# Layer 1's attention: V of two heads on the two column halves of TensorE's array, their sums of weights likewise, and V kept without ones between the heads

## The chip, the cores and the metric

One Trainium2 chip, one program on its 8 cores. Each core computes one of the 8 sequences of the batch (2048 tokens of 1024 features) on its own; the cores exchange nothing. The metric is the device time of the slowest core in microseconds, as the median of several executions. Besides the plain timings there is one profiled execution for each kernel; the trace that is read here is that of its slowest core, core 0.

## The reference, cut to what matters

The network has two layers, each with an attention block and a feed-forward block, each followed by a layer norm. The change touches the attention of the second layer (layer 1) alone:

```
qkv = encodings @ attn_W + attn_b
qkv = qkv.reshape(b, n, H, 3 * HS).transpose(0, 2, 1, 3)      # H = 16 heads, HS = 64
q, k, v = jnp.split(qkv, 3, axis=-1)
scores = jnp.einsum('bhki,bhqi->bhkq', k, q) / math.sqrt(HS)
mask = jnp.arange(n)[:, None] <= jnp.arange(n)[None, :]       # causal
scores = jnp.where(mask, scores, jnp.float32(NEG_INF))
prob = jax.nn.softmax(scores, axis=2)                          # over the keys k
combined = jnp.einsum('bhkq,bhkl->bhql', prob, v)
out = combined.transpose(0, 2, 1, 3).reshape(b, n, d)
return out @ out_W + out_b
```

## The kernel before

The program is written per engine: one function for each engine's queue (`pe_program`, `act_program`, `dve_program`, `pool_program`, `sp_program`), and semaphores between them. The order on each engine is the order in which its function is written. Layer 1's attention consists of two stages, and barriers separate the stages: `ends(stage)` drains an engine, and `begin(e, stage)` waits until TensorE, ScalarE and VectorE have all ended the stage ahead.

**Stage qkv.** Q and K are computed first (64 chains of 8 matmuls, L1005 and L1009 evict them). Then come 16 token tiles of V: for each tile, TensorE runs 16 matmuls (L283) and two of one row that add the bias (L287) into two PSUM banks, and VectorE copies the result into SBUF (L1017). Tile tt uses the PSUM pair tt % 2, so TensorE can start tile tt only when VectorE has copied tile tt - 2. V lies in SBUF in groups of 192 columns for a pair of heads: 64 columns of the even head, 64 columns of ones, 64 columns of the odd head. The ones are written by two memsets (L1012), which stand on VectorE ahead of the first copy.

**Stage attn.** A step is (t, qc, kt, q0): head pair t of 8, a block qc of 512 queries, a tile kt of 128 keys, and the first query q0 in the block that this key tile reaches. There are 320 steps, of which 224 have all 512 queries and 32 each have 384, 256 and 128. The 4 last steps of each block cross the diagonal. For each step:

- `scores(n)` on TensorE (L478): two matmuls, one for each head, each with 64 rows (the head's features), on the two row halves of the array, into the two banks of `PSW[n % 2]`. It waits for ScalarE's `exp` of step n - 2.
- `exp` on ScalarE (L655): both heads at once, 1024 elements in each partition when the step is a full one, into `prob(n)`, one of 4 buffers.
- On diagonal steps a triangular mask on GpSimd (L1219).
- `values(n)` on TensorE (L494): two matmuls of 128 rows and 128 columns. For the even head the weights are [V | ones], so its output has V's product in partitions 0 to 63 and the sum of the probabilities in 64 to 127; for the odd head they are [ones | V]. The two go to the two banks of `PSW[2 + u % 2]`, where u = 4 t + qc counts the blocks, and are accumulated over the block's 4, 8, 12 or 16 steps.

TensorE's order is scores(n + 2), values(n), scores(n + 3), values(n + 1) and so on.

When a block u is complete, VectorE moves the two sums onto the partitions of the other operand (L1030 and L1031, 64 partitions each, out of PSUM into `XST`), takes the reciprocal (L1033) and multiplies each head with it (L1037, two instructions of 64 partitions). The first `values` of block u + 2 waits for this, since it uses the same PSUM pair. Blocks of a head pair have 4, 8, 12 and 16 steps, and then the next head pair starts again with 4.

After the stage comes oproj (the output projection), which begins when all three engines have ended attn.

Of the kernel before, what the change touches and what calls it, by code (L numbers as in the profile page):

```python
# [11 lines left out]
ALU = mybir.AluOpType  # L12
# [9 lines left out]
T = 2048  # L22
TT = T // 128
QC = T // 512
CW = 512
# [43 lines left out]
def build_core_program(table, final):  # L69
# [31 lines left out]
    with contextlib.ExitStack() as ctx:  # L101
# [3 lines left out]
        def sig(name, step=1):  # L105
            return Sig(ctx.enter_context(nc.semaphore(name)), name, table, final, step)
# [3 lines left out]
        G3 = BIG[:, 16384:32768]  # L110
        G4 = BIG[:, 32768:49152]
        GV = BIG[:, 49152:49152 + TT * NH * 65]
# [28 lines left out]
        PSW = [ctx.enter_context(nc.psum_tensor(f"ps{i}", [128, 1024], F32)) for i in range(4)]  # L141
        PS = [PSW[i // 2][:, i % 2 * 512:i % 2 * 512 + 512] for i in range(6)]
# [6 lines left out]
        dv = sig("dve_written")  # L149
# [26 lines left out]
        def blk(buf, b, w, c0=0, c1=None, p0=0, p1=128):  # L176
            return buf[p0:p1, b * w + c0:b * w + (w if c1 is None else c1)]
# [3 lines left out]

        def vtile(kt):

            return blk(GV if kt < 8 else G3, kt % 8, 1536)

        def prob(n):

            return G3[:, 12288 + n % 4 * 1024:13312 + n % 4 * 1024].rearrange("p (h c) -> p h c", c=512)
# [84 lines left out]
        def pe_program(h):  # L273
# [21 lines left out]
            for idx, (kind, n) in enumerate(RING):  # L295
# [3 lines left out]
                if kind == "p":  # L299
                    w, tt = WHAT[n // 16], n % 16  # L300
# [9 lines left out]
                elif kind == "ss":  # L310
                    e.wait_ge(dv.at("qpbd"))
                    e.wait_ge(dv.at("kt", QC - 1))
                    for half in range(2):
                        qc = 2 * n + half
                        last = chain([pair[0:16, half * 512:half * 512 + 512]],
                                     [QPBD[:, ft * NH:(ft + 1) * NH] for ft in range(FT)],
                                     [[blk(G4, ft, T, qc * CW, qc * CW + CW)] for ft in range(FT)])
# [34 lines left out]
            for b in range(8):  # L352
                last = h.matmul(KVB[b // 3][:, b % 3 * 130:b % 3 * 130 + 130], BR[0:1, 1056 + b * 128:1184 + b * 128],
                                BR[0:1, b * 130:b * 130 + 130], start=False, stop=(b in (2, 5, 7)))
# [30 lines left out]
            for tc in range(QC):  # L385
                e.wait_ge(ac.at("at", tc))
                for k2 in range(32):
                    n = tc * 32 + k2
# [11 lines left out]
                for k2 in range(32):  # L400
                    e.wait_ge(w2_ld[k2 % 8].at("mlp", tc, k2))
                    for j in range(4):
                        for half in range(2):
                            last = h.matmul(DB[j][half], blk(G3, k2, 512, j * 128, j * 128 + 128),  # L404
                                            blk(WAB, k2 % 8, 1024, half * 512, half * 512 + 512),
                                            start=(k2 == 0), stop=False)
                    if k2 == 0:
                        for j in range(4):
                            for ft in range(FT):
                                tt = tc * 4 + j  # L410
                                last = h.matmul(DB[j][ft // 4][:, ft % 4 * 128:ft % 4 * 128 + 128],
                                                blk(G1, ft, T, tt * 128, tt * 128 + 128), ident[:, :],
                                                start=False, stop=False)
                    if k2 < 31:
                        last.then_inc(*mm.inc("mlp", "down", tc, k2))
                for j in range(4):
                    for half in range(2):
                        last = h.matmul(DB[j][half], ones[0:1, 0:128], BR[0:1, half * 512:half * 512 + 512],
                                        start=False, stop=True)
# [29 lines left out]
            for i in range(64):  # L449
                qk, qc, t = i // 32, i // 8 % 4, i % 8  # L450
# [33 lines left out]
            def values(n):  # L484
                t, qc, kt, q0 = STEPS[n]
                u = t * QC + qc
                if kt >= 4 * qc:
                    e.wait_ge(pl.at("attn", "mask", n))
                else:
                    e.wait_ge(ac.at("attn", "p", n))  # L490
                if kt == 0 and u >= 2:
                    e.wait_ge(dv.at("attn", "out", u - 2))
                for hd in range(2):
                    last = h.matmul(PSW[2 + u % 2][:, hd * 512 + q0:hd * 512 + 512],  # L494
                                    vtile(kt)[:, t * 192 + hd * 64:t * 192 + hd * 64 + 128],
                                    prob(n)[:, hd, q0:512], start=(kt == 0), stop=(kt == 4 * qc + 3))
                last.then_inc(*mm.inc("attn", "v", n))
            scores(0)
            scores(1)
            for n in range(len(STEPS)):  # L500
                if n + 2 < len(STEPS):
                    scores(n + 2)
                values(n)
# [16 lines left out]
            for qc in range(QC):  # L520
                e.wait_ge(dv.at("mix", "mixed", qc))
                for i in range(8):
                    n = qc * 8 + i
# [3 lines left out]
                    if i % 2:  # L527
                        j = i // 2
                        tt = qc * 4 + j
# [5 lines left out]
                for j in range(4):  # L535
                    tt = qc * 4 + j
# [151 lines left out]
        def dve_program(h):  # L688
# [3 lines left out]
            def ends(stage):  # L692
                h.drain().then_inc(*dv_end.inc(stage))

            def after():

                e.wait_ge(dv.now())
# [155 lines left out]
            for tt in range(TT):  # L853
# [4 lines left out]
                                op=ALU.mult).then_inc(*dv.inc("phik", tt))  # L858
# [93 lines left out]
            for tc in range(QC):  # L952
# [7 lines left out]
                for j in range(4):  # L960
                    tt = tc * 4 + j
# [39 lines left out]
            for i in range(64):  # L1001
                qk, qc, t = i // 32, i // 8 % 4, i % 8
# [4 lines left out]
                else:  # L1007
                    e.wait_ge(x2_st.at(TT - 1))
                    h.tensor_scalar(blk(G2, t, T, qc * CW, qc * CW + CW), PS[i % 4][:, :], cols["abk"][:, t:t + 1],  # L1009
                                    None, op0=ALU.add).then_inc(*dv.inc("qkv", "qk", i))  # L1010
            for buf in (GV, G3):
                h.memset(buf[:, 0:8 * 1536].rearrange("p (g c) -> p g c", c=192)[:, :, 64:128], 1.0).then_inc(*dv.inc())  # L1012
            for tt in range(TT):
                e.wait_ge(mm.at("qkv", "v", tt))
                for c in range(2):
                    for hd in range(2):
                        h.tensor_copy(vtile(tt)[:, c * 768:c * 768 + 768].rearrange("p (g c) -> p g c", c=192)  # L1017
                                      [:, :, hd * 128:hd * 128 + 64],
                                      PS[(tt % 2) * 2 + c].rearrange("p (g c) -> p g c", c=128)
                                      [:, :, hd * 64:hd * 64 + 64]).then_inc(*dv.inc("qkv", "v", tt))  # L1020
            ends("qkv")
            begin(e, "attn")

            for u in range(NH // 2 * QC):
                t, qc = divmod(u, QC)
                o = PSW[2 + u % 2]
                s = XST[:, u % 2 * 512:u % 2 * 512 + 512]
                e.wait_ge(mm.at("attn", "v", STEPS.index((t, qc, 4 * qc + 3, 384))))
                after()
                h.tensor_copy(s[0:64, :], o[64:128, 0:512]).then_inc(*dv.inc())  # L1030
                h.tensor_copy(s[64:128, :], o[0:64, 512:1024]).then_inc(*dv.inc())  # L1031
                after()
                h.reciprocal(s, s).then_inc(*dv.inc())  # L1033
                after()
                for hd in range(2):
                    base = hd * 64
                    h.tensor_tensor(blk(G4, t, T, qc * CW, qc * CW + CW, base, base + 64),  # L1037
                                    o[base:base + 64, hd * 512:hd * 512 + 512], s[base:base + 64, :], op=ALU.mult
                                    ).then_inc(*dv.inc("attn", "out", u))
            ends("attn")  # L1040
            begin(e, "oproj")
            for i, v in enumerate(("mu_r", "mu_k")):
# [27 lines left out]
            for qc in range(QC):  # L1070
# [10 lines left out]
                for j in range(4):  # L1081
                    tt = qc * 4 + j
# [344 lines left out]
```

## Time and profile before

| | us |
|---|---|
| median of 3 runs | 2409.92 (2409.46 to 2410.15) |
| span of the profiled execution, slowest core | 2392.6 |
| spans of the 8 cores in it | 2362.6 to 2392.6 |
| VectorE, TensorE, ScalarE busy in it | 1632.3, 2019.9, 710.1 |
| first scores to last V matmul of attn, core 0 | 1760.5 to 2083.1 |

The span runs from the first to the last instruction of the core. The plain timing is 17.3 us longer, with what lies around the program. Only 322.6 us of the span are the stage whose inner loop is changed, and about 63 us more are the V part of the stage before it.

### The profile page before, as it was taken

The page shows a single profiled execution, that of the slowest core. Times are in us where ns is not written, and L with a number is a line of the kernel's source. Part 1 is how long each engine was busy: PE and PEld are TensorE (multiplying, and loading weights), DVE is VectorE, ACT ScalarE, POOL GpSimd, SP SyncE. Part 2 cuts the span into 40 slices and gives each one's busy share as a digit, 9 for nine tenths or more (in the row PEclk, how much of TensorE's full clock was granted, in tenths as well). Part 3 has the DMA queues.
Part 4 walks back from the last instruction along what each step waited for, and adds up shares of the span by engine and source line. Part 5 has one row for each costly group of instructions (what it writes and reads, how often), then busy time and mean ns, then how long its engine had stood idle before and what let it go on. Part 6 is the DMA issues. An engine that isn't in the chain of part 4 may idle for free.

```text
span 2392.6 us, 28502 instructions; the slowest of 8 cores (2362.6 to 2392.6 us)
## 1 busy us (share of the span) xinstructions
PE 2019.9 (84%) x9468; PEld 843.1 (35%) x9468; DVE 1632.3 (68%) x2446; ACT 710.1 (30%) x971; POOL 397.7 (17%) x529
## 2 busy tenths in 40 slices
PE   5867898799598999578999999879988888798787
PEld 1322333344243444234444444334322222233333
DVE  3658888475888888658888888734445666546665
ACT  1442322470211203011221122100047888623222
POOL 5222134013332323200000000100022222210000
PEclk9998898899798999889999999989999999899889
DMA  9995247739244454973122121490020000091001
GB/s 152 156 132 88 62 106 167 159 58 250 89 150 145 129 172 100 241 158 84 42 42 43 43 37 39 74 184 1 1 36 1 1 1 1 2 178 33 36 36 71
DMA packets 279791, 209.25 MB, mean 87 GB/s; under 512 B 224224, under 2 KB 228576, under 8 KB 278112
## 3 DMA queue, kind: packets, MB, share of 16 engines
q1 hardware_dynamic: 241632, 104.63, 20.3%
q0 software_dynamic: 38016, 102.80, 20.2%
q8 instruction: 79, 1.29, 0.2%
q14 instruction: 64, 0.52, 0.1%
HBM read 174.36 MB, written 38.27 MB: 89 GB/s over the span
## 4 chain that ended last, share of the span: by engine, by line
PE 37%; DVE 32%; DMA 8%; issue 8%; ACT 7%; SPq 5%; POOL 2%; DVEq 1%; POOLq 0%; ACTq 0%
PE ps L283 31%; ACT BIG L655 6%; DMA BIG<-BIG 4%; DVE BST L748 4%; SPq L1260 3%; PE ps L494 3%; DVE QG L716 2%; DVE QSC L737 2%; DVE BIG L1059 2%; SPq L1235 1%; DMA XST<-w_up 1%; PE ps L478 1%; DVE QSC L939 1%; DVE QG L931 1%; DVE QSC L726 1%
## 5 line engine op out<-in xcount | busy, mean ns | idle before, releaser
L283 PE MATMUL ps<-BIG 128*128 128x512 f16 x5568 | 1261.4, 387 | 231.2 <-DVE BIG L966 40.1
L283 PEld LDWEIGHTS ps<-BIG 128*128 128x128 f16 x5568 | 545.6, 100 | 925.3 <-issue 345.5
L655 ACT ACTIVATE BIG<-ps 128x1024 f16<-128x1024 f32 (+1 forms) x320 | 261.9, 932 | 57.8 <-PE ps L478 57.4
L404 PE MATMUL ps<-BIG 128*128 128x512 f16 x1024 | 233.5, 390 | 38.4 <-DMA BIG<-w2scr 33.8
L494 PE MATMUL ps<-BIG 128*128 128x512 f16 (+3 forms) x640 | 182.2, 368 | 36.2 <-POOL BIG L1219 18.0
L1126 POOL TENSOR_TENSOR bct<-QSC,QG 128x1024 f16<-128x1024 f16 (+1 forms) x57 | 112.1, 1967 | 469.9 <-DVE QSC L737 455.3
L622 ACT ACTIVATE BIG<-ps,consts_f_s 128x512 f16<-128x512 f32 x128 | 87.5, 687 | 339.2 <-PE ps L283 338.6
L283 PE MATMUL ps<-BIG,KVN 128*128 128x512 f16 (+1 forms) x768 | 161.2, 370 | 22.5 <-DVE bct L988 21.5
L404 PEld LDWEIGHTS ps<-BIG 128*128 128x128 f16 x1024 | 101.0, 100 | 169.1 <-issue 58.8
L748 DVE BATCH_NORM_STATS2 BST<-ps 128x6 f32<-128x512 f32 x128 | 82.9, 690 | 74.7 <-PE ps L287 69.4
L478 PE MATMUL ps<-BIG 64*128 64x512 f16 (+3 forms) x640 | 119.2, 364 | 14.1 <-ACT BIG L655 11.7
L1219 POOL TENSOR_TENSOR BIG<-BIG,consts_b_s 128x256 f16<-128x256 f16 x128 | 84.3, 670 | 232.9 <-ACT BIG L655 231.8
L283 PEld LDWEIGHTS ps<-BIG,KVN 128*128 128x128 f16 x768 | 75.3, 99 | 108.9 <-issue 37.1
L553 ACT ACTIVATE BST<-BST,EPSC 128x1 f32<-128x1 f32 x96 | 28.1, 293 | 287.0 <-DVE BST L769 209.2
L1033 DVE RECIPROCAL XST<-XST 128x512 f32<-128x512 f32 x32 | 107.3, 3353 | 3.3
L1030 DVE COPY XST<-ps 64x512 f32<-64x512 f32 x32 | 22.2, 693 | 125.0 <-PE ps L494 124.2
L478 PEld LDWEIGHTS ps<-BIG 64*128 64x128 f16 x640 | 36.4, 93 | 144.9 <-issue 144.9
L1136 POOL DMA_DIRECT2D BIG<-awq x8 | 4.4, 584 | 491.5 <-PE ps L283 491.5
L494 PEld LDWEIGHTS ps<-BIG 128*128 128x128 f16 x640 | 37.9, 98 | 105.4 <-issue 103.1
L553 ACT ACT_TABLE_LOAD x22 | 28.2, 1283 | 139.9 <-DVE BST L750 139.9
L641 ACT ACTIVATE XST<-ps 128x512 f16<-128x512 f32 x32 | 19.1, 597 | 147.4 <-PE ps L283 147.3
L716 DVE TENSOR_REDUCE QG<-ROT 128x64 f32<-128x1024 f32 (+1 forms) x33 | 39.2, 1187 | 32.9 <-DMA ROT<-w_down 15.3
(178 smaller groups left out, 2083.5 us busy)
## 6 DMA issues: line engine op xcount, KB each, us to landing
BIG<-w2scr SPq DMA_DIRECT2D x128, 256.0 KB, 4.2
wgoA<-bct POOLq DMA_DIRECT2D x33, 256.0 KB, 2.7
w2scr<-W POOLq DMA_DIRECT2D x32, 256.0 KB, 5.7
BIG<-W POOLq DMA_DIRECT2D x8, 1024.0 KB, 32.8
y<-BIG SPq DMA_DIRECT2D x16, 512.0 KB, 2.7
XST<-w_gate POOLq DMA_DIRECT2D x12, 512.0 KB, 10.5
XST<-w_up POOLq DMA_DIRECT2D x11, 512.0 KB, 6.0
ROT<-w_up POOLq DMA_DIRECT2D x11, 512.0 KB, 4.8
```

The lines of the kernel that those rows point to most:

```text
L283: last = h.matmul(bank, lhs[j], rhs[j][b], start=(j == 0), stop=(j == n - 1 and extra is None))
L404: last = h.matmul(DB[j][half], blk(G3, k2, 512, j * 128, j * 128 + 128), blk(WAB, k2 % 8, 1024, half * 512, half * 512 + 512), start=(k2 = ...
L478: last = h.matmul(PSW[n % 2][:, hd * 512 + q0:hd * 512 + 512], blk(G2, t, T, kt * 128, kt * 128 + 128, hd * 64, hd * 64 + 64), blk(G1, t, ...
L494: last = h.matmul(PSW[2 + u % 2][:, hd * 512 + q0:hd * 512 + 512], vtile(kt)[:, t * 192 + hd * 64:t * 192 + hd * 64 + 128], prob(n)[:, hd, ...
L622: h.activation(blk(G3, k2, 512), PSW[0 if tc else 3][:, k2 % 2 * 512:k2 % 2 * 512 + 512], AF.Gelu, bias=cols["b1"][:, k2:k2 + 1]).then_inc ...
L655: h.activation(prob(n)[:, :, q0:512], PSW[n % 2][:, :].rearrange("p (h c) -> p h c", c=512)[:, :, q0:512], AF.Exp).then_inc(*ac.inc("attn" ...
L716: h.tensor_reduce(QG[:, 0:ng], grp(x), axis=AX.X, op=ALU.max, apply_absolute_value=True).then_inc(*dv.inc())
L748: h.bn_stats(BST[:, b + 6 * i:b + 6 * i + 6], src[:, i * 512:i * 512 + 512]).then_inc(*dv.inc())
L1033: h.reciprocal(s, s).then_inc(*dv.inc())
L1126: h.tensor_tensor(result_of(k)[:, 0:w].rearrange("p (g c) -> p g c", c=16), QSC[:, 2048:2048 + w].rearrange("p (g c) -> p g c", c=16), QG[ ...
L1219: h.tensor_tensor(p, p, cs["trimask"][:, :].unsqueeze(1).broadcast_to([128, 2, 128]), op=ALU.mult).then_inc(*pl.inc("attn", "mask", n))
L1260: h.dma_start_transpose(out=gate_up(c, up), in_=dram["wgoA"][r0:r0 + w, :]).then_inc(*ft_ld[c].inc("ffn"))
```

## The change

Three things are changed together.

1. V lies in SBUF as it comes, 1024 columns for each of the 16 token tiles, all in `GV`. Ones are 64 columns at the start of `G3`, written by one small memset.
2. `values(n)` issues four matmuls of 128 rows and 64 columns where there were two of 128 columns. The first two are V of the even head into partitions 0 to 63 and V of the odd head into partitions 64 to 127 of one bank; the other two have the ones as their weights and put the sums of the two heads on the same partitions of the next bank. In the built program the four carry a tile size of 128 rows by 64 columns, at column position 0, 64, 0, 64. The moving data are the same as before, but each head's probabilities are now streamed twice.
3. On VectorE the sums are now on the right partitions, so the block's end is one reciprocal that reads PSUM and one multiplication, both of 128 partitions. In the qkv stage V is copied with two instructions of 512 columns for each token tile in place of four of 256.

```diff
         def vtile(kt):
-            return blk(GV if kt < 8 else G3, kt % 8, 1536)
+            return blk(GV, kt, 1024)
...
+                o = PSW[2 + u % 2]
                 for hd in range(2):
-                    last = h.matmul(PSW[2 + u % 2][:, hd * 512 + q0:hd * 512 + 512],
-                                    vtile(kt)[:, t * 192 + hd * 64:t * 192 + hd * 64 + 128],
-                                    prob(n)[:, hd, q0:512], start=(kt == 0), stop=(kt == 4 * qc + 3))
+                    h.matmul(o[hd * 64:hd * 64 + 64, q0:512], vtile(kt)[:, t * 128 + hd * 64:t * 128 + hd * 64 + 64],
+                             prob(n)[:, hd, q0:512], start=(kt == 0), stop=(kt == 4 * qc + 3))
+                for hd in range(2):
+                    last = h.matmul(o[hd * 64:hd * 64 + 64, 512 + q0:1024], G3[:, 0:64], prob(n)[:, hd, q0:512],
+                                    start=(kt == 0), stop=(kt == 4 * qc + 3))
                 last.then_inc(*mm.inc("attn", "v", n))
...
-            for buf in (GV, G3):
-                h.memset(buf[:, 0:8 * 1536].rearrange("p (g c) -> p g c", c=192)[:, :, 64:128], 1.0).then_inc(*dv.inc())
+            h.memset(G3[:, 0:64], 1.0).then_inc(*dv.inc())
             for tt in range(TT):
                 e.wait_ge(mm.at("qkv", "v", tt))
                 for c in range(2):
-                    for hd in range(2):
-                        h.tensor_copy(vtile(tt)[:, c * 768:c * 768 + 768].rearrange("p (g c) -> p g c", c=192)
-                                      [:, :, hd * 128:hd * 128 + 64],
-                                      PS[(tt % 2) * 2 + c].rearrange("p (g c) -> p g c", c=128)
-                                      [:, :, hd * 64:hd * 64 + 64]).then_inc(*dv.inc("qkv", "v", tt))
+                    h.tensor_copy(vtile(tt)[:, c * 512:c * 512 + 512], PS[(tt % 2) * 2 + c]
+                                  ).then_inc(*dv.inc("qkv", "v", tt))
...
-                h.tensor_copy(s[0:64, :], o[64:128, 0:512]).then_inc(*dv.inc())
-                h.tensor_copy(s[64:128, :], o[0:64, 512:1024]).then_inc(*dv.inc())
-                after()
-                h.reciprocal(s, s).then_inc(*dv.inc())
-                after()
-                for hd in range(2):
-                    base = hd * 64
-                    h.tensor_tensor(blk(G4, t, T, qc * CW, qc * CW + CW, base, base + 64),
-                                    o[base:base + 64, hd * 512:hd * 512 + 512], s[base:base + 64, :], op=ALU.mult
-                                    ).then_inc(*dv.inc("attn", "out", u))
+                h.reciprocal(s, o[:, 512:1024]).then_inc(*dv.inc())
+                after()
+                h.tensor_tensor(blk(G4, t, T, qc * CW, qc * CW + CW), o[:, 0:512], s, op=ALU.mult
+                                ).then_inc(*dv.inc("attn", "out", u))
```

On TensorE, these are the rows of the first steps of the attn stage in the kernel before. A row is a line of the kernel, the operation, what it writes and reads, its output's partitions by its columns, and how many stand together.

```order
L494 MATMUL ps<-BIG 128x512 x2
L478 MATMUL ps<-BIG 128x128 x2
L494 MATMUL ps<-BIG 128x384 x2
L478 MATMUL ps<-BIG 128x512 x2
L494 MATMUL ps<-BIG 128x256 x2
```

The same place in the changed kernel, where L478 is scores as before, L495 is V and L498 the sums:

```order
L495 MATMUL ps<-BIG 64x512 x2
L498 MATMUL ps<-BIG 64x512 x2
L478 MATMUL ps<-BIG 128x128 x2
L495 MATMUL ps<-BIG 64x384 x2
L498 MATMUL ps<-BIG 64x384 x2
L478 MATMUL ps<-BIG 128x512 x2
L495 MATMUL ps<-BIG 64x256 x2
L498 MATMUL ps<-BIG 64x256 x2
```

No matmul has moved past another; each pair of 128 output partitions has become two pairs of 64, so 640 matmuls are added.

On VectorE, the rows from the last evictions of K to the second block of attn, in the kernel before:

```order
L1009 TENSOR_SCALAR BIG<-ps,consts_f_s 128x512 x32
L1012 MEMSET BIG 128x64x64 x2
L1017 CAST BIG<-ps 128x4x64 x64
L1030 COPY XST<-ps 64x512
L1031 COPY XST<-ps 64x512
L1033 RECIPROCAL XST<-XST 128x512
L1037 TENSOR_TENSOR BIG<-ps,XST 64x512 x2
```

And in the changed kernel, down to the second block's end:

```order
L1012 TENSOR_SCALAR BIG<-ps,consts_f_s 128x512 x32
L1014 MEMSET BIG 128x64
L1018 CAST BIG<-ps 128x512 x32
L1029 RECIPROCAL XST<-ps 128x512
L1031 TENSOR_TENSOR BIG<-ps,XST 128x512
L1029 RECIPROCAL XST<-ps 128x512
L1031 TENSOR_TENSOR BIG<-ps,XST 128x512
```

The two large memsets ahead of V's copies have become a small one, and the end of a block has gone from five instructions to two.

## Rows read from the trace of the kernel before

**Rows 1.** The page's first line: the span of the slowest core.

```profile
span 2392.6 us, 28502 instructions; the slowest of 8 cores (2362.6 to 2392.6 us)
```

**Rows 2.** Windows in attn: busy us (instructions) by engine; PEclk 1.00 is 2.4 GHz.

```profile
core 0: us, PE busy (x) PEld busy (x) DVE busy (x) ACT busy (x) POOL busy (x), PEclk, DMA share, GB/s
...
1772.00:2083.50 311.50, 267.72 (x1256) 72.87 (x1256) 188.14 (x155) 256.44 (x314) 81.60 (x124) 0.95 0.01 2
...
1850.36:1853.77 3.41, 3.16 (x9) 0.61 (x10) 3.17 (x4) 1.02 (x1) 0.00 (x0) 0.50 0.00 0
```

**Rows 3.** Timeline of ScalarE in attn: start us, us together, operation, count.

```profile
1828.47 13.21 ACT L655 ACTIVATE BIG<-ps 128x1024 f16<-128x1024 f32 x15 [0.37 <-PE ps L478]
```

**Rows 4.** Timeline of TensorE over a full step, same columns.

```profile
1900.60 0.39 PE L478 MATMUL ps<-BIG 64*128 64x512 f16 x2
1900.92 0.61 PE L494 MATMUL ps<-BIG 128*128 128x512 f16 x2
1901.52 0.39 PE L478 MATMUL ps<-BIG 64*128 64x512 f16 x2
```

**Rows 5.** Timeline at V's first tiles in stage qkv, with TensorE and VectorE.

```profile
1694.90 3.47 DVE L1012 MEMSET BIG<- 128x4096 f16 x1 [0.80 <-PE ps L287]
...
1697.61 0.60 PE L287 MATMUL ps<-BR,ones 1*128 1x512 f16 x2
1698.29 2.67 DVE L1017 CAST BIG<-ps 128x256 f16<-128x256 f32 x8
...
1699.79 5.30 PE L283 MATMUL ps<-BIG 128*128 128x512 f16 x16 [1.57 <-DVE BIG L1017]
...
1705.02 0.60 PE L287 MATMUL ps<-BR,ones 1*128 1x512 f16 x2
...
1705.55 3.63 PE L283 MATMUL ps<-BIG 128*128 128x512 f16 x16
```

**Rows 6.** Who waited for whom in attn: us, times, longest us.

```profile
PE ps L494 <- POOL BIG L1219: 18.0, 30, 2.7
PE ps L494 <- DVE BIG L1037: 16.4, 7, 2.7
```

**Rows 7.** Timeline at the change from head pair 1 to 2.

```profile
1843.64 0.27 PE L494 MATMUL ps<-BIG 128*128 128x128 f16 x2
1844.09 0.69 DVE L1030 COPY XST<-ps 64x512 f32<-64x512 f32 x1 [8.21 <-PE ps L494]
...
1847.92 0.39 PE L478 MATMUL ps<-BIG 64*128 64x512 f16 x2 [0.31 <-ACT BIG L655]
1849.06 1.41 DVE L1037 TENSOR_TENSOR BIG<-ps,XST 64x512 f16<-64x512 f32 x2
...
1850.61 1.01 PE L494 MATMUL ps<-BIG 128*128 128x512 f16 x2 [2.30 <-DVE BIG L1037]
...
1853.60 0.67 PE L494 MATMUL ps<-BIG 128*128 128x512 f16 x2
```

**Rows 8.** Groups in attn by shape: count, busy us, mean ns, idle before.

```profile
L1033 DVE RECIPROCAL XST<-XST 128x512 f32<-128x512 f32 x32 | 107.3, 3353 | 3.3
...
L494 PEld LDWEIGHTS ps<-BIG 128*128 128x128 f16 x640 | 37.9, 98 | 105.4 <-issue 103.1
...
L1030 DVE COPY XST<-ps 64x512 f32<-64x512 f32 x32 | 22.2, 693 | 125.0 <-PE ps L494 124.2
```

**Rows 9.** Timeline: the first V pair of attn, and VectorE at its end.

```profile
1766.54 1.01 PE L494 MATMUL ps<-BIG 128*128 128x512 f16 x2 [2.66 <-POOL BIG L1219]
...
2083.35 0.69 DVE L1030 COPY XST<-ps 64x512 f32<-64x512 f32 x1 [8.21 <-PE ps L494]
...
2088.31 1.41 DVE L1037 TENSOR_TENSOR BIG<-ps,XST 64x512 f16<-64x512 f32 x2
```

**Rows 10.** Timeline in layer 0: weights of 16 columns, loads (PEld) and matmuls.

```profile
272.14 3.77 PEld L283 LDWEIGHTS ps<-BIG,QPBD 128*16 128x16 f16 x19 [0.42 <-issue]
272.15 4.05 PE L283 MATMUL ps<-BIG,QPBD 128*16 128x512 f16 x18
```

## The prediction

> **What bounds the kernel now.** I read the span first [rows 1], then the windows of the stage, and see three engines with much work in attn: in 311.5 us TensorE is busy for 267.7, ScalarE for 256.4 and VectorE for 188.1 [rows 2]. Such shares don't say who sets the pace, so I went to the timeline. From 1828.47 ScalarE runs 15 `exp` back to back for 13.21 us with no idle time between them [rows 3]: in the inside of a block ScalarE is the bound. A full step takes 0.92 us there, from the scores pair at 1900.60 to the next at 1901.52 [rows 4].
>
> TensorE is only a little below it. From the start of a scores pair to the start of the V pair is 0.32 us, and from there to the next scores 0.60 [rows 4]. The second could be shorter: the pair of bias matmuls in the V stage, also 512 columns each and also followed by a change of the array's mode, lets the next chain start after 0.53 us (1705.02 to 1705.55) [rows 5]. TensorE's own need in a full step is thus about 0.32 + 0.53 = 0.85 us, 0.06 us under ScalarE's 0.92. This 0.06 is the number on which the change turns.
>
> The list of waits shows two long ones that TensorE's V matmuls have: 18.0 us for GpSimd's mask in 30 diagonal steps, which the change leaves, and 16.4 us in 7 places for VectorE's end of a block [rows 6]. The 7 are the changes of head pair. There a block of 16 steps is followed by one of only 4, and VectorE hasn't finished the long one when TensorE wants its PSUM pair back.
>
> **The change part by part.**
>
> *The V stage.* The second memset, begun at 1694.90, runs 3.47 us; the copies of tile 0 start only behind it at 1698.29, and TensorE, done with its second tile's bias pair at 1698.2, waits 1.57 us for them [rows 5]. Without the memsets tile 0 is copied while tile 1 is computed, and this wait is gone. The chain behind it takes 5.30 us where the next one takes 3.63 [rows 5]; so the wait has a slow stretch after it. I count both: 1.57 + 1.67 = 3.2 us. The copies themselves change from four to two for each tile, and are hidden behind 4 us of matmuls but for the last one; 512 columns out of PSUM take 0.69 us [rows 8], so two take 1.38 where eight of the old ones take 2.67, four 1.34 [rows 5]. Nothing.
>
> *The change of head pair.* Now the last V pair starts at 1843.64, VectorE starts at 1844.09 and is done at 1849.06 + 1.41 = 1850.47; TensorE goes on at 1850.61 after 2.30 us [rows 7]. VectorE's new work is a reciprocal of 3.35 us [rows 8], a gap of 0.11 as now, and one multiplication of 0.70 (half of 1.41) [rows 7]. That ends at 1844.09 + 4.16 = 1848.25. TensorE wants the bank behind its scores of 1847.92, that is 0.32 later, at 1848.24. The wait falls to nothing, though with nothing to spare. All 7 give 16.4 us [rows 6]. The unknown is a reciprocal that reads PSUM: at least 3.35 us as on SBUF, at most 3.35 + 0.69, a whole pass over the same elements out of PSUM [rows 8]. The upper end leaves 7 x 0.69 = 4.8 us of wait. I take the lower, since the multiplication, which reads PSUM too, costs the same as the copy.
>
> *The clock behind it.* After the wait the matmuls are slow: from the V pair at 1850.61 to the one two steps on at 1853.60 are 2.99 us [rows 7], where 2 x 0.92 would do, so 1.15 us are lost. The granted clock is 0.50 from 1850.36 to 1853.77, the 1.2 GHz level [rows 2]. 7 x 1.15 = 8 us; I count 7, since low activity around the diagonal could leave one of them. The lower bound is nothing.
>
> *The end of the stage.* VectorE's chain runs from 2083.35 to 2088.31 + 1.41 = 2089.72, that is 6.37 us [rows 9], with TensorE idle and oproj waiting. With 4.16 it gives 2.2 us.
>
> *The four matmuls.* Everything depends on this. A full step's V part had two matmuls of 512 columns, one after the other. It now has four. If the two on different column halves run at once, as the two on different row halves do, the array is occupied as long as before. Those: the scores pair, 2 x 512 columns, is followed by V after 0.32 us, while a V pair needs 0.53 and the chain with weights of 16 columns runs at (4.05 - 0.38) / 17 = 0.216 us for each matmul [rows 4, 5, 10]. Two in a row would take 0.43 and the change of mode 0.1; 0.32 fits only two at once. No row shows column halves. Bounds: at best no change; at worst all four in a row, 0.43 us more. I take them as concurrent.
>
> The page "TensorE: Matmul & The Clock Gate" of the Trainium skill, section on packing small matmuls, says that tiles on different column groups run at the same time and gives 2.38 times the speed for three of them; by that the V part would stay at its 0.53 us and the stage at ScalarE's pace.
>
> *The loads.* There are four weight loads for two. In the steady state a load costs nothing visible: with weights of 16 columns the load of the next goes on under the current matmul, still at 0.216 us each [rows 10]. But the first load behind a change of mode can't hide, and each half has its own. Nearest rows: nothing (rows 10) to the whole 98 ns of a load [rows 8] twice, 0.19 us in a step. I take 0.03, inside the 0.06 of slack, and 1 us for the whole stage for steps where the slack is used already.
>
> Sum against the profiled execution: 2392.6 - 3.2 - 16.4 - 7 - 2.2 + 1 = 2364.8, a gain of 27.8. The median lies 17.3 above the span, which nothing here changes: 2409.9 - 27.8 = 2382.
>
> **The rivals.** What an extra time e in a full step costs is 224 x (e - 0.06) us, since 224 steps have all 512 columns.
>
> 1. *The column halves don't run at once* (the change then ends slower). TensorE becomes the bound. With 2400 columns in a microsecond and two changes of mode of 0.11: a full step is 5 x 0.213 + 0.22 = 1.29 us, and 1.02, 0.75 and 0.49 for the narrower ones, together 224 x 1.29 + 32 x 2.26 = 361 us, and about 10 of the 18.0 us for the mask stay. So 371 where now 316.4 us lie between the first V pair (1766.54) and the last (0.45 us ahead of VectorE's 2083.35, as 1843.64 is of 1844.09) [rows 7, 9]: 55 more, less 3.2 and 2.2: +49, 2459. For it: no row shows two column tiles at once. Against it: the row halves do it. It decides from e = 0.06 + 27.8 / 224 = 0.18 us on, less than half of its 0.43.
>
> 2. *The loads come into the open*, e between 0.06 and 0.18. The gain shrinks; half-way, at 0.12, by 13 us: 2396. The page "TensorEngine Tiling (Array Packing)" of the Trainium skill, under restrictions, says that column tiling disables the fast weight load, and the page on TensorE gives columns / 1.2 ns for a load, 53 ns for 64 columns. No row here shows it. Both loads in the open would make e 0.107 and the time 2393.
>
> 3. *The wait at the head pairs takes another form*: VectorE's reciprocal is slower on PSUM, and the clock still falls. 16.4 becomes 11.6, 7 becomes 0: 2394.
>
> 4. *The changes of mode cost more* between row halves and column halves than between row halves and the full array (0.11 now). Two in each step; from 0.09 us more each it decides against the change: 2410 and above.
>
> **How the numbers follow.** Concurrent and cheap: 0.48, 2382, with a range of its own of 2376 (the extra 1 us not needed, the clock's 8 us all returned, some more at oproj's start, which is also at 1.2 GHz) to 2390. Rival 1: 0.27, 2450 to 2475. Rival 2: 0.15, 2384 to 2410. Rival 3: 0.05. Rival 4: 0.05. A range of 8 in 10 has to take in rivals 2 and 3 and reach into rival 1: 2376 to 2464. Faster by over 0.2% (4.8 us, about what a measurement of this kernel can tell from no change): 0.47 + 0.14 + 0.05 = 0.66. Within 0.2%: 0.04. Slower: 0.30.
>
> **What would show it.** In the timeline of attn, L495 and L498 together from the start of V to the next scores: 0.53 to 0.60 us, and 0.92 for a step if the halves run at once; 0.96 and 1.3 if not. In the list of waits, "PE ps L495 <- DVE" gone or below 2 us. ScalarE's runs of `exp` without idle time as now; if instead it waits for L478 in every step, TensorE has become the bound. The end of the stage: VectorE 4.2 us. The V stage: no 5.30 in its third chain. The prediction is wrong above all if the two halves are issued together and stream one after the other, or if a row half must be drained at more cost before a column half may load.

## The result

| | before | changed |
|---|---|---|
| median of the plain runs, us | 2409.92 | 2378.66 |
| ratio changed to before, 95% interval | | 0.986 (0.983 to 0.989) |
| span of the profiled execution, slowest core, us | 2392.6 | 2375.0 |

The changed kernel is 31.3 us faster by the medians, and 24 to 37 us by a later set of runs on another occasion (0.9873, interval 0.9846 to 0.9900; it is run e8 below). The forecast was 2382, from a gain of 27.8. Executions in which the cores of a die ran at a lower clock (here one of each kernel, 2568 us before and 2556 changed) stand in the medians, but are left out of the ratios.

The two spans differ by 17.6 us only. They should not be compared alone. The 17.3 us between the median before (2409.92) and its profiled span (2392.6) aren't what lies around the program, as I had written: wherever the spans of the cores are on record with the time, the time is 1.5 to 1.6 us above the slowest core's span. The profiled execution of the kernel before was one of its quick ones. And the stretch ahead of V's first tile, in layer 0 and the feed-forward, ends at 1672 to 1694 us on the 8 cores of the one profile and at 1680 to 1702 on those of the other, though nothing in it was changed. The stages in question repeat much better, so I read these on all 8 cores (mean, lowest and highest core):

| us | V's tiles, from the first bias pair to the first scores | attn, from the first scores to VectorE's last multiplication | from there to the end |
|---|---|---|---|
| before | 66.8 (65.3 to 67.0) | 328.7 (326.7 to 330.1) | 301.7 |
| changed | 63.6 (63.6 to 63.6) | 304.3 (304.1 to 304.6) | 302.7 |

3.2 and 24.4 us, together 27.6. The spread of attn before, from 326.7 to 330.1, goes with the clock: behind the first 11 us of the stage the core with 326.7 spends 20.5 us at the lower of the two levels, and the two cores with about 330 spend 34.1 us there. In the changed kernel no core spends any there, and all 8 agree within 0.5 us.

**The profile after.** The first line of the page, and then the window of attn (the columns are in the first row; the clock is the seventh number, 1.00 is 2.4 GHz):

```profile
span 2375.0 us, 29621 instructions; the slowest of 8 cores (2346.9 to 2375.0 us)
```

```profile
core 1: us, PE busy (x) PEld busy (x) DVE busy (x) ACT busy (x) POOL busy (x), PEclk, DMA share, GB/s
...
1777.00:2065.00 288.00, 259.73 (x1884) 81.95 (x1882) 124.32 (x62) 254.17 (x314) 81.50 (x124) 1.00 0.02 4
```

Against [rows 2] VectorE has a third less to do, and the granted clock is 1.00 in place of 0.95. ScalarE's runs of `exp` without idle time are what they were, 15 in 13.22 us against 13.21 [rows 3]:

```profile
1829.86 13.22 ACT L658 ACTIVATE BIG<-ps 128x1024 f16<-128x1024 f32 x15 [0.38 <-PE ps L478]
```

The timeline of TensorE over a full step, which answers to [rows 4]; L495 is V and L498 the sums:

```profile
1905.20 0.39 PE L478 MATMUL ps<-BIG 64*128 64x512 f16 x2
1905.52 0.41 PE L495 MATMUL ps<-BIG 128*64 128x512 f16 x2
1905.76 0.38 PE L498 MATMUL ps<-BIG 128*64 128x512 f16 x2
1906.12 0.39 PE L478 MATMUL ps<-BIG 64*128 64x512 f16 x2
```

Two matmuls of 512 columns on different column halves take 0.41 us together from the first start to the last end; two in a row took 0.61 [rows 4]. The second pair starts 0.24 us after the first. So the halves run at once, and from V to the next scores are 0.60 us, as before. The loads of the weights, as groups in attn (count, busy us, mean ns; the last number is idle time), where 128 columns took 98 ns [rows 8]:

```profile
L498 PEld LDWEIGHTS ps<-BIG 128*64 128x64 f16 x638 | 37.6, 109 | 0.0
L495 PEld LDWEIGHTS ps<-BIG 128*64 128x64 f16 x638 | 37.1, 106 | 87.2 <-issue 85.0
```

The V stage, which answers to [rows 5]. The memset of 64 columns takes 0.11 us, tile 0 is copied while tile 1 is computed, and the third chain (1706.43) starts right behind the bias pair and takes 3.63 us:

```profile
1698.07 0.11 DVE L1014 MEMSET BIG<- 128x64 f16 x1
...
1701.80 0.60 PE L287 MATMUL ps<-BR,ones 1*128 1x512 f16 x2
...
1702.51 1.29 DVE L1018 CAST BIG<-ps 128x512 f16<-128x512 f32 x2 [4.32 <-PE ps L287]
...
1705.89 0.60 PE L287 MATMUL ps<-BR,ones 1*128 1x512 f16 x2
...
1706.43 3.63 PE L283 MATMUL ps<-BIG 128*128 128x512 f16 x16
```

The waits in attn (who waited for whom: us, times, longest), which answer to [rows 6]:

```profile
ACT BIG L658 <- PE ps L478: 37.4, 65, 3.5
PE ps L495 <- POOL BIG L1212: 20.3, 33, 2.8
...
PE ps L495 <- DVE BIG L1031: 0.4, 1, 0.4
```

The 16.4 us in 7 places for VectorE have become 0.4 in one. The mask's wait, on the other hand, is 20.3 us in 33 places, where it was 18.0 in 30. The change from head pair 1 to 2, which answers to [rows 7]:

```profile
1845.06 0.25 PE L495 MATMUL ps<-BIG 128*64 128x128 f16 x2
...
1845.54 3.36 DVE L1029 RECIPROCAL XST<-ps 128x512 f32<-128x512 f32 x1 [10.48 <-PE ps L498]
...
1849.00 0.69 DVE L1031 TENSOR_TENSOR BIG<-ps,XST 128x512 f16<-128x512 f32 x1
...
1849.39 0.39 PE L478 MATMUL ps<-BIG 64*128 64x512 f16 x2 [0.29 <-ACT BIG L658]
...
1849.84 0.41 PE L495 MATMUL ps<-BIG 128*64 128x512 f16 x2
...
1850.71 0.41 PE L495 MATMUL ps<-BIG 128*64 128x512 f16 x2
```

VectorE ends at 1849.69, and TensorE starts the new block's V 0.45 us behind its scores, where 0.32 is the least: of the 2.30 us about 0.1 remains, too little for the list of waits. It is the same at 6 of the 7 changes, and 0.5 at the last. The next V pair follows after 0.87 us, so the slow stretch is gone too. The reciprocal that reads PSUM takes 3.36 us where the one on SBUF took 3.35 [rows 8]. And the end of the stage, which answers to [rows 9]:

```profile
2065.58 3.36 DVE L1029 RECIPROCAL XST<-ps 128x512 f32<-128x512 f32 x1 [10.48 <-PE ps L498]
2069.04 0.69 DVE L1031 TENSOR_TENSOR BIG<-ps,XST 128x512 f16<-128x512 f32 x1
```

4.15 us against 6.37.

### The profile page after: what moved, and what is told of

The parts are those of the page before. It is cut to its first block, busy times and chain, and to the rows that moved or that the text cites. A ratio compares the mean times of both kernels' runs of the same rounds, so it can differ in the third digit from the quotient of the medians.

```text
span 2375.0 us, 29621 instructions; the slowest of 8 cores (2346.9 to 2375.0 us)
## 1 busy us (share of the span) xinstructions
PE 2029.0 (85%) x10108; PEld 857.0 (36%) x10108; DVE 1559.0 (66%) x2317; ACT 707.5 (30%) x971; POOL 397.8 (17%) x529
## 4 chain that ended last, share of the span: by engine, by line
PE 38%; DVE 30%; ACT 8%; issue 8%; DMA 6%; SPq 6%; POOL 3%; DVEq 1%; POOLq 0%; ACTq 0%
PE ps L283 33%; ACT BIG L658 7%; DVE BST L751 4%; SPq L1253 3%; DVE QG L719 2%; DVE QSC L740 2%; SPq L1228 2%; DVE BIG L1052 2%; PE ps L495 1%; DVE QSC L942 1%; DVE QG L934 1%; DMA XST<-w_up 1%; DVE QSC L729 1%; DVE QSC L732 1%; DVE XST L734 1%
## 5 line engine op out<-in xcount | busy, mean ns | idle before, releaser
L283 PEld LDWEIGHTS ps<-BIG 128*128 128x128 f16 x5568 | 547.9, 100 | 913.1 <-issue 368.9
L658 ACT ACTIVATE BIG<-ps 128x1024 f16<-128x1024 f32 (+1 forms) x320 | 259.5, 937 | 37.5 <-PE ps L478 37.4
L1029 DVE RECIPROCAL XST<-ps 128x512 f32<-128x512 f32 x32 | 107.5, 3358 | 171.2 <-PE ps L498 170.5
L283 PE MATMUL ps<-BIG,KVN 128*128 128x512 f16 (+1 forms) x768 | 169.2, 384 | 20.0 <-DVE bct L991 19.1
L404 PEld LDWEIGHTS ps<-BIG 128*128 128x128 f16 x1024 | 100.7, 100 | 178.8 <-issue 67.8
L495 PE MATMUL ps<-BIG 128*64 128x512 f16 (+3 forms) x640 | 120.7, 371 | 21.8 <-POOL BIG L1212 20.3
L478 PE MATMUL ps<-BIG 64*128 64x512 f16 (+3 forms) x640 | 115.9, 353 | 13.3 <-ACT BIG L658 11.2
L498 PE MATMUL ps<-BIG 128*64 128x512 f16 (+3 forms) x640 | 114.9, 350 | 0.0
L478 PEld LDWEIGHTS ps<-BIG 64*128 64x128 f16 x640 | 36.4, 93 | 130.2 <-issue 130.2
L495 PEld LDWEIGHTS ps<-BIG 128*64 128x64 f16 x640 | 37.2, 106 | 87.9 <-issue 85.8
L719 DVE TENSOR_REDUCE QG<-XST 128x64 f32<-128x1024 f32 (+1 forms) x35 | 41.6, 1189 | 39.7 <-DMA XST<-w_down 24.5
```

What stands on the lines that cost most here:

```text
L283: last = h.matmul(bank, lhs[j], rhs[j][b], start=(j == 0), stop=(j == n - 1 and extra is None))
L478: last = h.matmul(PSW[n % 2][:, hd * 512 + q0:hd * 512 + 512], blk(G2, t, T, kt * 128, kt * 128 + 128, hd * 64, hd * 64 + 64), blk(G1, t, ...
L495: h.matmul(o[hd * 64:hd * 64 + 64, q0:512], vtile(kt)[:, t * 128 + hd * 64:t * 128 + hd * 64 + 64], prob(n)[:, hd, q0:512], start=(kt == 0 ...
L498: last = h.matmul(o[hd * 64:hd * 64 + 64, 512 + q0:1024], G3[:, 0:64], prob(n)[:, hd, q0:512], start=(kt == 0), stop=(kt == 4 * qc + 3))
L658: h.activation(prob(n)[:, :, q0:512], PSW[n % 2][:, :].rearrange("p (h c) -> p h c", c=512)[:, :, q0:512], AF.Exp).then_inc(*ac.inc("attn" ...
L719: h.tensor_reduce(QG[:, 0:ng], grp(x), axis=AX.X, op=ALU.max, apply_absolute_value=True).then_inc(*dv.inc())
```

## The experiments

All were made from one of the two kernels. The stage lengths that are given are read as in the table above. In all of them, as in the kernels, the time outside the stages varies by some us from profile to profile, so the stages carry the verdicts, and the ratios stand beside them.

**e4: the old block end with the new matmuls.**

```diff
-                h.reciprocal(s, o[:, 512:1024]).then_inc(*dv.inc())
+                h.tensor_copy(s[0:64, :], o[0:64, 512:1024]).then_inc(*dv.inc())
+                h.tensor_copy(s[64:128, :], o[64:128, 512:1024]).then_inc(*dv.inc())
+                after()
+                h.reciprocal(s, s).then_inc(*dv.inc())
                 after()
-                h.tensor_tensor(blk(G4, t, T, qc * CW, qc * CW + CW), o[:, 0:512], s, op=ALU.mult
-                                ).then_inc(*dv.inc("attn", "out", u))
+                for b0 in (0, 64):
+                    h.tensor_tensor(blk(G4, t, T, qc * CW, qc * CW + CW, b0, b0 + 64), o[b0:b0 + 64, 0:512],
+                                    s[b0:b0 + 64, :], op=ALU.mult).then_inc(*dv.inc("attn", "out", u))
```

> The changed kernel with the old length of VectorE's work at a block's end: two copies of 64 partitions, the reciprocal on SBUF, and two multiplications of 64 partitions. TensorE's matmuls and the memset stay as in the changed kernel. If the gain is VectorE's earlier release of the PSUM pair, nearly all of it goes away: 16.4 us of waits in 7 places, about 7 us of slow clock behind them and 2.2 us at the end of the stage, so about 25 us above the changed kernel, 2404, and the granted clock falls again at each change of head pair. The rival, that the matmuls of 64 columns are themselves quicker or the dense V helps, predicts at most a few us above the changed kernel.

Measured: attn 330.3 us (327.1 to 332.7), 26.0 above the changed kernel; V's tiles 63.6 as in it. The ratio to before is 0.9991 (0.9958 to 1.0023). The wait is back in the list, and in the timeline the V pair that waited for VectorE:

```profile
PE ps L495 <- DVE BIG L1035: 15.9, 7, 2.3
```

```profile
1847.33 0.41 PE L495 MATMUL ps<-BIG 128*64 128x512 f16 x2 [2.27 <-DVE BIG L1035]
...
1848.41 0.64 PE L495 MATMUL ps<-BIG 128*64 128x512 f16 x2
...
1849.94 0.64 PE L495 MATMUL ps<-BIG 128*64 128x512 f16 x2
```

The window behind it shows the low clock (0.71, a mean of 0.5 and 1.0):

```profile
1849.00:1853.00 4.00, 3.92 (x24) 0.87 (x20) 3.86 (x3) 2.99 (x4) 1.18 (x2) 0.71 0.00 0
```

So VectorE's block end is the whole gain of attn. 15.5 of the 26.0 are the wait (15.9 against 0.4), 2.2 the end of the stage, and 8.3 are left for the slow matmuls behind the waits. A low clock follows all 7 waits on the core shown, but only 5 to 7 of them on the others.

**e5: the old matmuls with the new block end.** The sums aren't copied into `XST` here; it is filled with ones once, before the first block, and the reciprocal reads it there.

```diff
+            h.memset(XST[:, :], 1.0).then_inc(*dv.inc())
...
-                h.tensor_copy(s[0:64, :], o[64:128, 0:512]).then_inc(*dv.inc())
-                h.tensor_copy(s[64:128, :], o[0:64, 512:1024]).then_inc(*dv.inc())
-                after()
                 h.reciprocal(s, s).then_inc(*dv.inc())
                 after()
-                for hd in range(2):
-                    base = hd * 64
-                    h.tensor_tensor(blk(G4, t, T, qc * CW, qc * CW + CW, base, base + 64),
-                                    o[base:base + 64, hd * 512:hd * 512 + 512], s[base:base + 64, :], op=ALU.mult
-                                    ).then_inc(*dv.inc("attn", "out", u))
+                h.tensor_tensor(blk(G4, t, T, qc * CW, qc * CW + CW), o[:, 0:512], s, op=ALU.mult
+                                ).then_inc(*dv.inc("attn", "out", u))
```

> The kernel before with its two matmuls of 128 columns, its ones between the heads and its two large memsets, but with VectorE's work at a block's end cut to one reciprocal and one multiplication of 128 partitions. The output is not normalised and lacks V of the odd head; the amount of work is what matters. My theory: the attn stage takes the same time as in the changed kernel, about 304 us against 329 before, since the four matmuls cost nothing and bring nothing; with the memsets' 3 us it should stand at about 2382. If the four matmuls of the changed kernel cost something that the shorter block end pays for, this kernel's attn stage is shorter than 304 us by that.

Measured: attn 302.4 us (302.0 to 302.6), V's tiles 66.6, ratio to before 0.9917 (0.9872 to 0.9961), which takes in the 2382 expected. On TensorE's side only the mask's wait and one for ScalarE are left in attn, besides 1.7 us at its start:

```profile
PE ps L494 <- POOL BIG L1214: 20.2, 33, 2.7
PE ps L478 <- ACT BIG L655: 11.7, 31, 2.3
```

The stage is 1.9 us shorter than the changed kernel's. This is the price of four matmuls with four loads in place of two, together with V's other layout, which e5 doesn't have either: not nothing, and twice the 1 us that I had counted. None of it shows in the inside of a block: from one V pair to the next a full step takes 0.92 us in both. Against before the stage is 26.3 us shorter, of which the wait is 16.4 and the end 2.2; 7.7 are left for the clock. e4, with the new matmuls and the old end, is 1.6 us above before, but its cores spread over 5.6 us, so this can't confirm the price.

**e2: all four matmuls on one half**, the first rival measured by itself.

```diff
                 for hd in range(2):
-                    h.matmul(o[hd * 64:hd * 64 + 64, q0:512], ...
+                    p = hd * 64 if kt == 0 else 0
+                    h.matmul(o[p:p + 64, q0:512], ...
```

(the sums likewise; the `stop` flags follow).

> All four matmuls of a step go to the left column half (from the second key tile of a block on), so that nothing can stream at once; the right half of the output keeps only the first key tile's part, so the result leaves out most of the odd head's normalisation and mixes the heads. This is the price of the prediction's first rival, measured by itself. Expected by that rival's sum: TensorE is the bound at about 1.29 us for a full step, 361 us for all steps and some 10 us of waits, so about 49 us slower than before: 2459. If instead the gain of the change had nothing to do with the two halves running at once, the time would stay near 2379.

Measured: attn 374.5 us (374.3 to 374.9), ratio to before 1.0177 (1.0123 to 1.0231), so 43 us slower. The stages say the same: 45.8 more in attn and 3.2 less in V's tiles. The timeline of a full step:

```profile
1906.02 0.39 PE L478 MATMUL ps<-BIG 64*128 64x512 f16 x2
1906.34 0.62 PE L496 MATMUL ps<-BIG 128*64 128x512 f16 x2
1906.80 0.59 PE L500 MATMUL ps<-BIG 128*64 128x512 f16 x2
1907.33 0.39 PE L478 MATMUL ps<-BIG 64*128 64x512 f16 x2
```

The step takes 1.31 us, 0.99 of it for the four; in the changed kernel it is 0.92 and 0.60. That is the same work, the same number of loads and of changes of mode, and 70 us more in the stage. So the halves running at once is what makes the change affordable. The rival's sum was 6 us too high (+49): its 1.29 us for a step was nearly right, but of the 10 us of waits for the mask 4.6 are left, 7.4 with the 2.8 ahead of the first V pair:

```profile
PE ps L496 <- POOL BIG L1214: 7.4, 9, 2.8
```

**e1: half by half.** V and sums of the left half, then V and sums of the right.

```diff
                 for hd in range(2):
                     h.matmul(o[hd * 64:hd * 64 + 64, q0:512], vtile(kt)[:, t * 128 + hd * 64:t * 128 + hd * 64 + 64],
                              prob(n)[:, hd, q0:512], start=(kt == 0), stop=(kt == 4 * qc + 3))
-                for hd in range(2):
                     last = h.matmul(o[hd * 64:hd * 64 + 64, 512 + q0:1024], G3[:, 0:64], prob(n)[:, hd, q0:512],
                                     start=(kt == 0), stop=(kt == 4 * qc + 3))
```

> The four matmuls of a step in another order: V and sums of the even head (left half, left half), then V and sums of the odd head (right half, right half). Same work, same loads. My theory is that the halves stream at once only where neighbours in the queue are on different halves, since matmuls start in the order of the queue. Then only the middle two overlap, a step takes three streams of 512 columns instead of two, TensorE needs 0.21 us more and becomes the bound: by 224 x (0.21 - 0.06) about 34 us above the changed kernel, so about 2412, no faster than before. The rival theory is that each half has its own queue and the order does not matter: then the time stays at that of the changed kernel, about 2379.

Here my theory failed, and its rival held: the order does not matter. Attn takes 304.4 us (304.1 to 304.7), the same as in the changed kernel; the ratio to before is 0.987 (0.982 to 0.992). The built program has on TensorE

```order
L495 MATMUL ps<-BIG 64x512
L497 MATMUL ps<-BIG 64x512
L495 MATMUL ps<-BIG 64x512
L497 MATMUL ps<-BIG 64x512
```

and the timeline of the step shows both matmuls of L495 ahead of both of L497:

```profile
1900.23 0.39 PE L478 MATMUL ps<-BIG 64*128 64x512 f16 x2
1900.56 0.41 PE L495 MATMUL ps<-BIG 128*64 128x512 f16 x2
1900.80 0.39 PE L497 MATMUL ps<-BIG 128*64 128x512 f16 x2
1901.15 0.39 PE L478 MATMUL ps<-BIG 64*128 64x512 f16 x2
```

From the first start to the next scores are 0.59 us, two streams of 512 columns and not three. So V of the right half, third in the program, starts before the sums of the left half, second in the program.

**e3: large memsets put back** into the changed kernel, into columns that nothing reads.

```diff
+            for c0 in (64, 128):
+                h.memset(G3[:, 0:8 * 1536].rearrange("p (g c) -> p g c", c=192)[:, :, c0:c0 + 64], 1.0).then_inc(*dv.inc())
             h.memset(G3[:, 0:64], 1.0).then_inc(*dv.inc())
```

> The changed kernel with two large strided memsets of 4096 elements in each partition put back ahead of V's first copy (into unused columns). My theory: only the V part of the stage before attn changes. TensorE waits about 1.6 us before the third token tile, and the chain behind it runs partly at the low clock, 5.3 us for 3.6; attn stays at 304 us. The V part is 3.2 us longer than in the changed kernel. The rival, that the memsets were hidden all along and only the narrower copies mattered, predicts no wait there.

Measured: V's tiles take 65.8 us (65.2 to 66.9) against 63.6, attn 304.0. There is one plain run (2375.42), so no ratio. The timeline of the slowest core:

```profile
1700.24 3.47 DVE L1015 MEMSET BIG<- 128x4096 f16 x1 [0.80 <-PE ps L287]
...
1703.70 2.42 DVE L1020 CAST BIG<-ps 128x512 f16<-128x512 f32 x4
...
1705.07 5.30 PE L283 MATMUL ps<-BIG 128*128 128x512 f16 x16 [1.52 <-DVE BIG L1020]
```

The wait of 1.5 us returns on every core; the slow stretch behind it, 1.67 us, returns on 3 of the 8 (66.9) and not on the others (65.2). So the 3.2 us that I expected come out as 2.2 in the mean: one part is wait, which is sure, and one part clock, which is not. On this core both are there. The narrower copies can be ruled out as the cause, since this kernel doesn't have them.

**e6 and e7: values one step later.** With VectorE's wait gone, 20.3 us of waiting for GpSimd's mask are left on TensorE. `values(n - 1)` in place of `values(n)` gives the mask a step's time. No buffer is added: the four of `prob` are enough.

```diff
                 if n + 2 < len(STEPS):
                     scores(n + 2)
-                values(n)
+                if n:
+                    values(n - 1)
+            values(len(STEPS) - 1)
```

e6 makes this edit in the changed kernel, e7 in the kernel before.

> The changed kernel with values(n - 1) instead of values(n) behind scores(n + 2) on TensorE, so that V's matmuls come one step after their mask could be ready. What the changed kernel still waits for on TensorE is GpSimd's mask, 20.3 us in 33 places, and ScalarE waits 37 us for scores that are queued behind those. Both should nearly vanish: with the durations of the trace of before the stage comes out at 288 to 290 us against 304, so about 15 us less, 2363. If the stage is bound by TensorE's own matmuls at the diagonals rather than by the mask, it stays within 5 us of 304.

> The kernel before with the same later values, and with its old matmuls and its long block end. The mask's wait goes here too, but VectorE's release of the PSUM pair still comes too late at each change of head pair: I expect 15 to 20 us of that wait to stay, and the clock to fall behind it, so the stage is at about 314 us against 329, and the time at about 2395. If the shorter block end no longer mattered once the values come later, this kernel would be level with the one above.

> The changed kernel itself, run beside the others on the same chip for a direct comparison. Attn stage of 304 us; the time 1.0 to 1.4% below the kernel before.

| | attn, us | ratio to before (interval) | mean of the executions in the ratio, us |
|---|---|---|---|
| e8, the changed kernel | 304.4 | 0.9873 (0.9846 to 0.9900) | 2372.6 |
| e6, changed, values later | 291.6 (291.1 to 292.6) | 0.9804 (0.9772 to 0.9836) | 2356.5 |
| e7, before, values later | 320.6 (320.4 to 320.9) | 0.9952 (0.9933 to 0.9970) | 2391.3 |

The kernel before had 2402.4 beside these. In e6 ScalarE's wait for scores, and TensorE's waits:

```profile
ACT BIG L660 <- PE ps L478: 22.1, 40, 3.4
...
PE ps L495 <- DVE BIG L1033: 4.1, 7, 0.8
...
PE ps L495 <- POOL BIG L1214: 2.4, 2, 2.2
```

and in e7:

```profile
PE ps L494 <- DVE BIG L1039: 19.8, 7, 3.2
...
PE ps L494 <- POOL BIG L1221: 2.1, 1, 2.1
```

The granted clock, the seventh number, is 1.00 in the window of e6 and 0.94 in that of e7:

```profile
1775.00:2050.00 275.00, 255.05 (x1872) 80.20 (x1870) 123.82 (x62) 252.13 (x311) 80.02 (x124) 1.00 0.00 1
```

```profile
1781.00:2082.00 301.00, 265.88 (x1249) 72.27 (x1248) 187.75 (x153) 254.78 (x312) 80.34 (x124) 0.94 0.02 4
```

In both, the mask's wait falls to about 2 us. The same edit is worth 12.8 us in the stage with the short block end and only 8.1 with the long one. The wait for VectorE is not the reason: it grows about as much in both, from 0.4 to 4.1 in e6 and from 16.4 to 19.8 in e7. Two things differ. The mask's wait had 20.3 us to give in the changed kernel and 18.0 in the one before. And the low clock stays in e7, on every core for 34.1 us behind the first 11 us of the stage, while 6 of the 8 cores of e6 have none there and 2 have 3.4. How the 4.7 us divide among the two was not measured.

e6 is faster than both kernels, by 2.0% than before. Its stage was expected at 288 to 290 and is 2 to 4 us longer: ScalarE still waits 22.1 us of its 37.4 for scores, where this was to nearly vanish, and the waits of 4.1 us for VectorE are new. The stage of e7 was expected at 314 and is 6.6 us longer, though the 15 to 20 us of wait for VectorE were right; what makes the rest was not measured.

## Why the prediction was right

*The array.* Taken as concurrent by likeness to the row halves; the timeline after (0.41 us for a pair) and e2 (70 us more in the stage when all four are on one half) show it. The Trainium skill's page "TensorE: Matmul & The Clock Gate", section on packing small matmuls, says the same of column groups, and the trace agrees: 0.41 us for the pair, where two in a row took 0.61. The same section says that matmuls start and end in the order of the program. e1 differs from that in the starts across the two halves: the measured 0.59 us leave no room for a third stream.

*The loads and changes of mode.* Forecast 1 us for the stage; measured 1.9 (e5 against the changed kernel). This term was mis-sized by half. It didn't matter beside 27. The trace has 0.60 us from V to scores as before, so ScalarE's pace covers whatever the loads cost in a full step. A load of 64 columns is not shorter than one of 128: 106 and 109 ns against 98. The page "TensorEngine Tiling (Array Packing)" of the Trainium skill, under restrictions, says that column tiling disables the fast weight load; with that the trace agrees, as far as half the columns take no less time. The page "TensorE: Matmul & The Clock Gate" of the Trainium skill, section on LDWEIGHTS, gives columns / 1.2 ns for a load, 53 ns for 64 columns, and here the trace differs. Two such loads in the open in each full step would, as an estimate from that figure, have been 10 us; the whole price was 1.9.

*The change of head pair.* 16.4 us forecast, 16.0 measured in the waits (16.4 to 0.4), and 15.5 by e4. With the 0.1 us at each of six changes that the list leaves out, V's starts behind their scores give 15.8. "Nothing to spare" was right too. That the reciprocal costs the same on PSUM, the open bound of up to 4.8 us, is shown: 3.36 against 3.35.

*The clock.* Forecast 7 us, with 8 as what the row gave; 8.3 by e4's remainder and 7.7 by e5's. Here the careful cut from 8 to 7 was wrong, by about 1 us: in the changed kernel the window has 1.00 from 1777 to 2065, so no low stretch is left at all. The 8 is a net figure. The prediction said that the change leaves the mask's wait of 18.0 us, but it rose to 20.3 (20.2 in e5, and 18.4 in e4 with the old end), so about 2 us of it had been hidden in the slow stretches. And it is a mean over cores, of which not all had a slow stretch behind each of the 7 waits.

*The end of the stage*: 2.2 us, measured 6.37 - 4.15 = 2.2.

*The V stage*: 3.2 us, measured 3.2. e3 shows that half of it is clock, and came back on 3 of 8 cores only; in the profile of before 7 of 8 had it.

*The sum*: 27.8 forecast, 27.6 in the two stages. That it is so close is partly luck, since the clock was taken 1 us too low and the wait and the four matmuls 1.5 too well. The medians say 31.3 and the intervals of the ratios about 24 to 41. Over the executions in the ratio the spans of all 8 cores have a mean of 2388.5 us before and 2358.4 in e8, so 30.1 less. What is above 27.6 is in stretches that weren't changed and vary between executions, and I call it unexplained rather than gained. The sum against the profiled execution, 2364.8, came out 10.2 below the span of 2375.0. The sentence beside it, that the median lies 17.3 above the span and nothing changes this, was wrong: the distance was 3.7 after, since most of it is the difference between executions. The 2382 hold without it, as they are the median less the gain.

*The rivals.* The first was priced at +49 and measured at +43: its step was nearly right (1.31 us for 1.29) and its waits were taken too high. The second and fourth together are what e5 measured, 1.9 us. The third didn't occur: the reciprocal takes 3.36 us on PSUM.

## What to carry to other kernels

When an engine is idle for only a few per cent of a loop, list its waits by who ended them, and look at where they lie: here 7 places held 16 us, most of them drew a stretch at 1.2 GHz behind them, together worth half as much again, and a shorter chain on an engine that seemed to have time removed both. Work of 64 output partitions for two heads can be put on the two column halves at little cost (1.9 us over 320 steps here, where ScalarE sets the pace of a full step), so the layout of the results may be chosen for the engine that reads them. After one wait is gone the next is often cheap to remove by order alone: V one step later gave 13 us more.

## What the hardware showed that I hadn't expected

Matmuls on different column halves did not start in the order of the program: with left, left, right, right in the queue, the first right one started with the first left one, and four streams of 512 columns took the time of two (0.59 us to the next scores, e1). With all four on one half they took 0.99 us (e2). Whether a half can run further ahead than one matmul was not tried.
